# Two interleaving rates: projection pieces per attention step, and normalisation pieces per global-net piece

## The diff under test

Two rates of `drive` are doubled. During attention two projection pieces, not one, follow each attention step until the projections are used up (after 22 steps instead of 43). In the normalisation six pieces, not three, precede each piece of the global net. The instructions, their operands and their engines stay the same.

```diff
         for j in range(NP):
             ga = gen_attention(j)
             gp = gen_projembed(j + 1) if j + 1 < NP else iter(())
-            drive((ga, 1), (gp, 1))
+            drive((ga, 1), (gp, 2))
...
-        drive((gen_norm(), 3), (gen_gc(), 1))
+        drive((gen_norm(), 6), (gen_gc(), 1))
```

## What the kernel has to compute

```python
x = layernorm(L0_attn_x)                        # per token
# attention, 16 heads of 64
q, k, v = x @ wq.T, x @ wk.T, x @ wv.T          # per head
q_mag, k_mag = softplus(q), softplus(k)
q_embed = stack(q_mag * cos(freqs), q_mag * sin(freqs))             # 128 wide
k_embed = stack(k_mag * cos(freqs + bias), k_mag * sin(freqs + bias))
attn = softmax(q_embed @ k_embed.T / 8) @ v @ wo.T
# FFN branch
gf = global_net(x.mean(axis=1))                 # 1024 -> 512 -> 256 -> 1
out = x
for _ in range(3):
    tf = coupling_net(out)                      # 1024 -> 1024 -> 512 -> 256 -> 1
    coupling = 0.1 + adaptive_range * (0.7 * gf + 0.3 * tf - 0.5) * 2
    out = out + coupling * twist(out)           # twist swaps and negates quarters
return L0_attn_x + attn + out
```

## The kernel as it stood

| | |
|---|---|
| time, two runs | 4096.57 and 4232.77 us |
| profiled execution | 4098.04 us, span 4096.5 us on the slowest core |
| spans of the cores | 4081.6 to 4096.5 us, granted clock 0.797 to 0.802 |
| busy, share of the span | PE 64%, DVE 34%, ACT 40%, POOL 1% |
| chain that ended last | PE 46%, DVE 22%, DMA 13%, issue 11%, ACT 5% |
| exponentials (ACT, 128x1024) | 1024, 1116 ns each |
| score matmuls (PE, 128x512) | 2048, 407 ns each |
| one global-net pair of matmuls in the chain | 1.80 us |

### Profiler output for the unedited kernel

The page is one execution under the profiler, slowest core; times in us unless marked ns, Lnnn a source line. Parts: engine busy times, 40 slices in busy tenths (PEclk is TensorE's granted clock), DMA queues, the critical chain, the costliest instruction groups (busy, mean ns, idle before and its releaser), DMA issues.

```text
span 4096.5 us, 35711 instructions; the slowest of 8 cores (4081.6 to 4096.5 us)
## 1 busy us (share of the span) xinstructions
PE 2636.7 (64%) x10486; PEld 1079.0 (26%) x10486; DVE 1402.4 (34%) x2359; ACT 1646.6 (40%) x2082; POOL 41.5 (1%) x80
## 2 busy tenths in 40 slices
PE   0437677677767957467523576677767876766664
PEld 0213222232222223223212222232222212323322
DVE  4353233322332323333346333322333142233333
ACT  2206565566655012122123465666656701222221
POOL 1000000000000000000000000000000000000000
PEclk9958898898988578678765788888889856777777
DMA  5540011100100131121233011001100003022121
GB/s 142 144 80 23 13 26 26 25 7 21 26 19 6 33 84 52 62 88 36 82 104 115 24 26 26 16 11 26 26 25 17 5 20 70 31 93 72 42 82 57
DMA packets 84371, 193.23 MB, mean 47 GB/s; under 512 B 25559, under 2 KB 28632, under 8 KB 84184
## 3 DMA queue, kind: packets, MB, share of 16 engines
q1 hardware_dynamic: 73240, 175.74, 14.2%
q0 software_dynamic: 10944, 15.21, 2.6%
HBM read 134.27 MB, written 41.94 MB: 43 GB/s over the span
## 4 chain that ended last, share of the span: by engine, by line
PE 46%; DVE 22%; DMA 13%; issue 11%; ACT 5%; SPq 1%; DVEq 1%; POOL 0%; ACTq 0%; POOLq 0%
PE ps_w L170 24%; PE ps_s L170 14%; PE ps_pv L170 8%; DVE stream L170 6%; DMA xt<-x 4%; ACT pt L170 3%; DMA tmp<-qmag 3%; DMA xt<-ffn_s 3%; DVE vp L170 2%; DVE qh L170 2%; DVE ke L170 1%; SPq L170 1%; DMA ke<-kmag 1%; DVE tmp L170 1%; DVE t L170 1%
## 5 line engine op out<-in xcount | busy, mean ns | idle before, releaser
L170 ACT ACTIVATE pt<-ps_s,cpool 128x1024 bf16<-128x1024 f32 x1024 | 1086.8, 1116 | 813.8 <-PE ps_s L170 810.6
L170 PE MATMUL ps_pv<-pt,vp 128*65 128x512 bf16 x2048 | 661.3, 407 | 293.9 <-DVE tmpB L170 232.0
L170 PE MATMUL ps_s<-qh,ke 128*128 128x512 bf16 x2048 | 662.2, 407 | 103.1 <-ACT pt L170 79.8
L170 PEld LDWEIGHTS ps_pv<-pt,vp 128*65 128x65 bf16 x2048 | 235.5, 118 | 575.0 <-issue 384.9
L170 PEld LDWEIGHTS ps_s<-qh,ke 128*128 128x128 bf16 x2048 | 173.8, 103 | 472.8 <-issue 394.6
L170 ACT ACTIVATE h<-ps_w,b1f 128x512 bf16<-128x512 f32 x192 | 132.3, 689 | 381.2 <-PE ps_w L170 381.2
L170 PE MATMUL ps_w<-ofm,w1t 128*128 128x512 bf16 x1024 | 253.5, 411 | 10.7 <-ACT ofm L170 10.7
L170 ACT CAST ofm<-ps_w 128x128 bf16<-128x128 f32 x256 | 49.9, 282 | 458.5 <-PE ps_w L170 458.4
L170 PE MATMUL ps_w<-ident,sbf 128*128 128x128 bf16 x512 | 64.7, 306 | 245.4 <-DVE sbf L170 245.4
L170 DVE COPY rowstg<-ps_pv 1x1024 f32<-1x1024 f32 x32 | 39.1, 1222 | 452.0 <-PE ps_pv L170 451.7
L170 PE MATMUL ps_w<-xnfm,wvt 128*128 128x512 bf16 x512 | 171.7, 473 | 9.6 <-DVE ke L170 6.7
(11 more groups left out here) (128 smaller groups left out, 2695.3 us busy)
## 6 DMA issues: line engine op xcount, KB each, us to landing
xt<-x SPq DMA_DIRECT2D x128, 512.0 KB, 4.1
ffn_s<-xt SPq DMA_DIRECT2D x32, 512.0 KB, 2.6
xt<-ffn_s SPq DMA_DIRECT2D x32, 512.0 KB, 4.0
out<-stream SPq DMA_DIRECT2D x32, 512.0 KB, 2.9
ke<-kmag SPq DMA_DIRECT2D x32, 256.0 KB, 3.9
qh<-qmag SPq DMA_DIRECT2D x32, 256.0 KB, 4.1
tmp<-qmag SPq DMA_DIRECT2D x32, 256.0 KB, 3.8
wqt<-wqT_s SPq DMA_DIRECT2D x16, 256.0 KB, 2.8
```

Of the source, the lines that this page charges most:

```text
L170: inst = getattr(engine, op.method)(*op.args, **op.kwargs)
```

## Timing with the edit

The edit cost 0.86% of the run time.

| | before | after |
|---|---|---|
| time, us: median (lowest) | 4122.93 (4092.46), 10 executions | 4189.48 (4129.06), 11 executions |
| ratio, 95% interval | 1 | 1.0086 [1.0072, 1.0101] |
| profiled execution, span | 4098.04, 4096.5 | 4140.74, 4139.2 |
| attention of sequence 1, sequence 2 (median of 8 cores) | 997.2, 986.0 | 1024.7, 1013.3 |
| last evacuation of sequence 1 to first scores of sequence 2 | 989.7 | 984.3 |

Both medians hold executions in which one die ran at a lower clock and the time was some per cent longer; the ratio leaves them out. The kernel is 0.86% slower, about 35 us. The stages in the table are worked out from the traces of all 8 cores: attention runs from the first score matmul of a sequence to the start of the last evacuation of `ps_pv`. It lost 55 us, and what lies behind it won 16 us.

The account below looks back on a forecast made before the run. TensorE was taken to bound the projection quarters, ScalarE's exponentials the quarters of attention alone. 4098 us plus 77 for 14 longer pairs minus 10 from the normalisation edit gave 4165 us, range 4100 to 4225.

Parts of the forecast that it names:

- The price of an interleaved step: In the q, k and v projection quarters: TensorE is the limit, each attention step costs its four matmuls, 0.86 us.
- the dense quarter: First quarter of a pair, holding all projections at two pieces per step: 76.9 us less 16 steps, about 64 us.
- The price of a step alone: In quarters of attention alone: the 16 steps taken out become another such quarter, 19.3 us each.
- ScalarE's exponentials being the limit: In quarters of attention alone: ScalarE's exponentials set the 19.3 us per quarter, read from the last pair.
- The sum: Whole kernel: a pair 5 to 6 us longer, 14 times, some 77 us; 10 us back; 4165 us, 1.6% slower.
- The stage in which VectorE makes the rotary products: Quarter with the rotary products: they still start just behind an evacuation, so its 32 us stays.
- The second edit: Normalisation: finishes earlier by the global net's pieces moved behind it; FFN weights perhaps 5 us earlier per batch, 10 us back.
- The way to the other side that was named: Projection quarters: TensorE's waits for DVE and ScalarE fall; first quarter 50 us, kernel about 3980 us; over 2% faster: 0.06.

## Review

### Why the direction was right and the sizes were off

**The main cause.** A head pair's projections have a part for q and k and then one for v, and attention steps (scores, exponential, product with V) run between their pieces. The kernel became slower because denser pieces push attention steps out of the v part, where leaving one out saves under 0.5 us, and let them run alone, where each costs about 1 us. With two pieces per step for v only the kernel took 1.0104 [1.0081, 1.0127] times as long as before and its two attention stages 49.5 us longer; with two pieces for q and k only it took 0.993 [0.9911, 0.9948] and the stages 33.6 us less. With both they took 55.6 us longer. So doubling the rate beside v cost 49.5 us on the kernel before and 89 us on top of doubled q and k. The traces put the 40 us between these on an evacuation (VectorE emptying the only `ps_pv` tile), which with q and k doubled falls into the v part and with both among the steps running alone; no run isolates it. Without those 40 us the two edits would about have cancelled out.

In the v part TensorE stands still between few matmuls until VectorE has copied: over the whole program its wait for the cast of v rose from 3.9 to 31.8 us, that for the copies in front of the next v matmuls from 2.9 to 14.9 us, and a v matmul took 538 instead of 473 ns. An attention step between them had covered these waits. The Trainium skill says on the page "PSUM — Partial Sum Buffer", section "Engine vs sequencer instructions", that matmuls start and complete in program order; the trace agrees, since during the 0.9 us waits for `tmpv` and `vp` no attention matmul starts.

**The price of an interleaved step, predicted 0.86 us.** The step that failed is the one price for both projection parts, "four matmuls take 0.86 us, which is also what an interleaved attention step costs there". In one pair the v part became 2.4 us shorter (38.0 to 35.6 us) for 5 steps fewer, under 0.5 us a step. The q and k part became 14.5 us shorter (37.7 to 23.2 us) for 11 steps fewer; without the evacuation and the five q matmuls that left it too, that is about 1.1 us a step, about what a step costs alone. The errors cancelled by luck: 11 steps at 1.1 us and 5 at 0.46 us make some 14 us, as predicted. With what else left the dense quarter it came to 61 us, where 64 were predicted.

**The price of a step alone, predicted 19.3 us per quarter.** In a middle pair of the trace after it was 19.6 and 20.5 us. Thirteen exponentials ran in 13.4 us, so 16 steps would take some 16.5 us (an estimate from that trace); the rest is the evacuation: TensorE waits 2.2 us for VectorE, then runs at its lower clock for 3.4 us, and ScalarE starves for 2.6 and 0.6 us. "ScalarE's exponentials being the limit" was about a third of the loss: with half of each exponential left out, doubling the rate still cost attention 34.8 us, where with the whole it cost 55.6 us. How much the clock behind the evacuation adds was not tried by itself.

**The sum.** A pair was predicted 5 to 6 us longer; medians over all cores show 3.2 us for a middle pair (129.7 to 132.9) and about 6 us for the first of each sequence, and the two attention stages 55 us where 77 were predicted. The stage in which VectorE makes the rotary products kept its 31.5 us, as said: it still starts just behind an evacuation.

**The second edit, predicted 10 us back.** By the stages of the trace it gave more: alone it left attention as it was and shortened the stages behind it by 17.5 us, though its whole time, 0.9979 [0.9941, 1.0017] of before, doesn't show a gain clear of noise. The normalisation went from 118.0 to about 108 us in each sequence, because three of the eight pairs of global-net matmuls (1.8 us each) and some of the net's small last pieces moved behind it, into the wait for the FFN weights. That wait grew by 3.6 us, in the first sequence only. So 67 us predicted became about 35: the loss was over a quarter smaller and the gain more than half as large again.

**The way to the other side that was named,** waits for VectorE and ScalarE falling with the steps, exists for ScalarE: the scores' waits for exponentials fell from 79.8 to 1.8 us over the program, and two pieces per step for q and k alone made the kernel 0.7% faster. For VectorE it went the other way, as the v part shows, and with the moved evacuation this outweighs it.

### What to carry to other kernels

Read the price of an interleaved step from each part of the work beside it, not from the mean, and take off what else left that part (here an evacuation and five matmuls). A step is a good filler where the in-order engine waits for another one (the v part, under 0.5 us a step), and fills nothing where it costs as much as alone (q and k with softplus, about 1.1 us). A rate can then differ by part; two pieces for q and k and one for v gave 0.993 [0.9911, 0.9948] from the same instructions. The Trainium skill, page "Perfetto Trace Analysis", section "Optimization Strategy", says that interleaving regimes whose most-contended engine differs may improve performance. The v part, where TensorE waits for VectorE, agrees: pushing attention steps out of it cost 1.0%. Beside q and k, whose softplus needs ScalarE as the attention steps do, it gave 0.7%.

### What was not expected

Two changes of rate that lost 49.5 us (v) and won 33.6 us (q and k) in the attention stages lost 55.6 us together, not 16 us. What a step costs alone seems to depend on whether an evacuation of the only `ps_pv` tile falls among the steps that were moved. Eleven such steps without one took 10.4 us and six 6.1 us, but the sixteen of the change, with one, 20.0 us; 16 exponentials at the pace of the trace would take some 16.5 us. That this accounts for the whole difference is read from the traces and wasn't isolated by a run.
